# A recommender with field attention: another order inside TensorE's slot, the store by Pool, sums three slots later, twins in thirds

### What does this kernel compute?

```python
emb = emb_tables[arange(26), sparse_idx]            # (16384, 26, 64), fp32
att = emb
for l in range(3):                                  # heads of 32
    q, k, v = (split_heads(att @ W[l]) for W in (Wq, Wk, Wv))
    attn = softmax(q @ k^T)
    att = relu(merge_heads(attn @ v) + att @ Wres[l])
h = relu(concat(X[:, 26:], emb.flat) @ dnn_W1 + dnn_b1)    # (1677 -> 256)
h = relu(h @ dnn_W2 + dnn_b2)                              # (256 -> 128)
logit = relu(X @ lin_W + lin_b) + concat(att.flat, h) @ out_W
return sigmoid(logit)
```

### What was edited?

- In TensorE's slot, the transposes, the dense products, the second dense layer and the final sums move from behind output and scores to between residual and output.
- The result's store is issued by Pool instead of SyncE, at the start of Pool's pass, and its landing is waited for after the gathers.
- VectorE sums a weighed chunk seven slots after its unit instead of four.
- The twins are copied in three parts (fields 0-7, 8-15, 16-25 of the gathered ones) instead of two, the four DMAs of the last part in two slots.

```diff
-EARLY_TWINS = 8
-EARLY_SLOT, LATE_SLOT = 15, 17
+TWIN_FROM = (0, 4, 8, TWINS)
+TWIN_SLOTS = ((13, 13, 13, 13), (15, 15, 15, 15), (17, 17, 19, 19))
...
-WEIGH, FINAL_SLOT, SIGMOID_SLOT = 4, 8, 9
+WEIGH, FINAL_SLOT, SIGMOID_SLOT = 7, 8, 9
...
 # SyncE, slot
-                i, there = turn(it, s, EARLY_SLOT, ahead=1)
-                if there:
-                    wait(sp, x0_ready, i * GROUPS + EARLY_TWINS // 2)
...
+                for k, slots in enumerate(TWIN_SLOTS):
+                    part = slice(TWIN_FROM[k], TWIN_FROM[k + 1])
+                    for d, at in enumerate(slots):
+                        i, there = turn(it, s, at, ahead=1)
+                        if there:
+                            e, t = divmod(d, 2)
+                            if d == 0:
+                                wait(sp, x0_ready, i * GROUPS + (part.stop + 1) // 2)
+                                sp.sem_inc(sp_cleared, 1)
+                                wait(sp, dnn_done, i)
+                                sp.sem_inc(sp_cleared, 1)
+                            sp.dma_start(x_dnn[halves[t], part, e, :],
+                                         by_field[halves[e], 2 * part.start + t:2 * part.stop:2, :]).then_inc(twin_loaded[k], 16)
...
                 i, there = turn(it, s, SIGMOID_SLOT, ahead=-1)
                 if there:
-                    wait(sp, result_ready, i + 1)
-                    sp.sem_inc(sp_cleared, 1)
-                    sp.dma_start(out[i], result[:, :]).then_inc(stored, 16)
...
 # Pool
+            def store(it):
+                wait(pool, result_ready, it + 1)
+                pool.sem_inc(cleared, 1)
+                pool.dma_start(out[it], result[:, :]).then_inc(stored, 16)
+
+            def is_stored(it):
+                pool.wait_ge(stored, (it + 1) * 16)
+                pool.sem_inc(result_free, 1)
...
-            with pool.Fori(2, ITERATIONS) as it:
+            gather(2, False, True)
+            for c in range(4, CHUNKS):
+                weigh(0, c)
+            with pool.Fori(3, ITERATIONS) as it:
+                store(it - 3)
                 gather(it, False, True)
+                is_stored(it - 3)
                 for c in range(4, CHUNKS):
                     weigh(it - 2, c)
...
 # TensorE, slot: order q/k products, values, residual, then
-    output (o_ps), scores (s_ps), transposes, dense products, second layer, final sums
+    transposes, dense products, second layer, final sums, output (o_ps), scores (s_ps)
...
 # VectorE
-                    wait(dve, stored, (i + 1) * 16)
+                    wait(dve, result_free, i + 1)
```

More of the change, by code:

```diff
@@ L136, in interacting_attention_recommender @@
         x0_ready = sem("x0_ready")
-        early_loaded = sem("early_loaded")
-        late_loaded = sem("late_loaded")
+        twin_loaded = [sem(f"twin_loaded{k}") for k in range(3)]
         qk_done, qk_ready = sem("qk_done"), sem("qk_ready")
@@ L157, in interacting_attention_recommender @@
         denom_ready, result_ready = sem("denom_ready"), sem("result_ready")
-        stored = sem("stored")
+        stored, result_free = sem("stored"), sem("result_free")
         cleared, sp_cleared, pe_cleared = (sem(n) for n in ("cleared", "sp_cleared", "pe_cleared"))
@@ L281, in slot @@
                         sp.dma_start(x_all[:, :, :], xt[i + 1]).then_inc(x_all_loaded, 16)
-            sp.sem_inc(stored, 16)
             over_slots(sp, slot)
             sp.wait_ge(idx_loaded, 16 * (ITERATIONS + 1))
-            sp.wait_ge(stored, 16 * (ITERATIONS + 1))
         @block.gpsimd
@@ L332, in gather @@
                             ).then_inc(gathered[g], 16)
+            def store(it):
[5 more added lines that the diff above has]
+                pool.sem_inc(result_free, 1)
+            pool.sem_inc(result_free, 1)
             gather(0, True, False)
             gather(1, False, False)
-            with pool.Fori(2, ITERATIONS) as it:
+            gather(2, False, True)
[3 more added lines that the diff above has]
+                store(it - 3)
                 gather(it, False, True)
+                is_stored(it - 3)
                 for c in range(4, CHUNKS):
                     weigh(it - 2, c)
+            store(ITERATIONS - 3)
+            is_stored(ITERATIONS - 3)
             for it in range(ITERATIONS - 2, ITERATIONS):
@@ L342, in _ @@
                     weigh(it, c)
+                store(it)
+                is_stored(it)
         @block.tensor
@@ L395, in slot @@
                                       start=True, stop=False, skip_group_check=True)
[L398 to L422, removed]
                 for g in range(GROUPS):
@@ L445, in slot @@
                             pe.wait_ge(dnn_w_loaded, DNN_LOADS)
-                            wait(pe, early_loaded, (i + 1) * 64)
                             wait(pe, x_den_loaded, (i + 1) * 16)
                             wait(pe, h2_ready, i)
-                        if k == EARLY_TWINS // PER_SLOT:
-                            wait(pe, late_loaded, (i + 1) * 64)
+                        for part in range(3):
+                            if k == TWIN_FROM[part] // PER_SLOT:
+                                wait(pe, twin_loaded[part], (i + 1) * 64)
                         for product in range(PER_SLOT * k, PER_SLOT * k + PER_SLOT):
@@ L488, in slot @@
                     last.then_inc(final_done, 1)
+                i, u, n, there = unit(it, s)
+                if there:
+                    wait(pe, v_ready, n + 1)
+                    wait(pe, pt_landed[u // 2 % 2], i * (UNITS // 4 * 64) + (u // 4 + 1) * 64)
+                    for g in range(QUADS):
+                        t, at = divmod(g, QUADS // SETS)
+                        for b in range(BLOCKS):
+                            e, h = divmod(b, HEADS)
+                            last = pe.matmul(o_ps[quads[b ^ (t * HEADS)], t, at * QCOLS:(at + 1) * QCOLS],
+                                             v_sb[u % VSLOTS][:, e, g, HD * h:HD * h + HD],
+                                             pt_bd[u // 2 % 2][:, :, u % 2, g * BLOCKS + b, 0:FIELDS], start=False, stop=True,
+                                             skip_group_check=True)
+                    last.then_inc(o_done, 1)
+                i, u, n, there = unit(it, s + SCORE)
+                if there:
+                    wait(pe, k_landed[u // 2 % 2], i * (UNITS // 4 * 64) + (u // 4 + 1) * 64)
+                    wait(pe, sub_done, n)
+                    for p in range(CHUNK):
+                        g, a = divmod(p, 4)
+                        queries = qk_sb[:, u % QSLOTS, :, :].rearrange("p k n -> p (k n)")[:, p * FIELDS:p * FIELDS + FP]
+                        last = pe.matmul(s_ps[quads[a], 0, g * QCOLS:(g + 1) * QCOLS], queries,
+                                         k_bd[u // 2 % 2][:, :, u % 2, p * FIELDS:(p + 1) * FIELDS], start=True, stop=True)
+                    last.then_inc(s_done, 1)
             over_slots(pe, slot)
@@ L553, in slot @@
                         if g == 0:
-                            wait(act, early_loaded, i * 64)
-                            wait(act, late_loaded, i * 64)
+                            for k in range(3):
+                                wait(act, twin_loaded[k], i * 64)
                         act.activation(by_field[:, fields, :].rearrange("p f n -> p (f n)"), td_ps[:, 0, 0:wide], ACT.Copy)
```

### What does the profiler show before the change?

One profiled execution on the slowest core, in us unless ns is written; L12 is line 12 of the kernel. 1 busy time (PEld: TensorE's weight loads), 2 busy tenths in 40 slices (PEclk: granted clock), 3 DMA queues, 4 the chain that ended last, 5 costly groups with the idle time before them and its releaser, 6 DMA issues.

```text
span 8346.7 us, 417934 instructions
## 1 busy us (share of the span) xinstructions
PE 6984.7 (84%) x178304; PEld 4832.2 (58%) x178304; DVE 5370.9 (64%) x9929; ACT 4112.3 (49%) x7361; POOL 3787.1 (45%) x3912
## 2 busy tenths in 40 slices
PE   5888888888888888888888888888888888888888
PEld 3555555555555555555555655555555555555555
DVE  4666666666666666666666666666666666666666
ACT  3455454454554545545445454454554544545444
POOL 6453443534535445344354453544534445344350
PEclk9999999999999999999999999999999999999999
DMA  4455554554545545455455554554545545555454
GB/s 104 112 126 116 118 123 111 122 118 117 122 111 124 121 110 127 114 120 121 112 122 118 117 122 111 123 121 110 126 111 118 122 113 123 121 115 124 110 123 102
DMA packets 741694, 981.27 MB, mean 118 GB/s; under 512 B 173609, under 2 KB 588598, under 8 KB 740150
## 3 DMA queue, kind: packets, MB, share of 16 engines
q1 hardware_dynamic: 633654, 846.79, 43.1%
q0 software_dynamic: 106496, 109.26, 6.5%
HBM read 116.47 MB, written 0.07 MB: 14 GB/s over the span
## 4 chain that ended last, share of the span: by engine, by line
POOL 27%; PE 23%; issue 16%; SPq 14%; DMA 11%; ACT 4%; DVE 3%; POOLq 0%; ACTq 0%; DVEq 0%
POOL rows L329 24%; SPq L227 9%; DMA k_bd<-qk_sb 8%; PE s_ps L420 5%; PE qk_ps L362 4%; PE o_ps L406 4%; PE td_ps L456 4%; SPq L239 4%; POOL weighed L304 3%; DMA pt_bd<-pt_sb 3%; ACT qk_sb L507 3%; PE v_ps L380 2%; PE o_ps L394 1%; SPq L250 1%; PE td_ps L435 1%
## 5 line engine op out<-in xcount | busy, mean ns | idle before, releaser
L329 POOL DMA_INDIRECT rows<-in_table,idx_now x3328 | 3200.6, 962 | 1201.0 <-issue 943.7
L591 DVE TENSOR_REDUCE row_max<-s_ps 128x16 f32<-128x416 f32 x1536 | 905.1, 589 | 2241.4 <-PE s_ps L420 2177.5
L420 PE MATMUL s_ps<-k_bd,qk_sb 128*32 128x104 f32 x49152 | 1510.7, 263 | 767.5 <-DMA k_bd<-qk_sb 613.6
L500 ACT ACTIVATE e_sb<-e_sb 128x416 f32<-128x416 f32 x1536 | 846.0, 551 | 2410.7 <-DVE e_sb L593 2372.6
L420 PEld LDWEIGHTS s_ps<-k_bd,qk_sb 128*32 128x32 f32 x49152 | 1215.6, 113 | 906.8 <-DMA k_bd<-qk_sb 724.8
L362 PE MATMUL qk_ps<-x,w_k 64*64 64x416 f32 x6144 | 1491.2, 562 | 259.3 <-issue 148.7
L406 PE MATMUL o_ps<-pt_bd,v_sb 128*32 128x104 f32 x49152 | 1489.6, 260 | 163.4 <-DMA pt_bd<-pt_sb 113.2
L380 PEld LDWEIGHTS v_ps<-w_v,x 64*64 64x64 f32 x49152 | 1083.6, 141 | 757.6 <-issue 756.7
L406 PEld LDWEIGHTS o_ps<-pt_bd,v_sb 128*32 128x32 f32 x49152 | 1118.1, 111 | 682.1 <-issue 620.0
L365 PE MATMUL qk_ps<-x,w_q 64*64 64x416 f32 x6144 | 1490.8, 563 | 0.0
L507 ACT ACTIVATE qk_sb<-qk_ps 128x832 f32<-128x832 f32 x1536 | 1318.7, 859 | 329.2 <-PE qk_ps L365 296.6
(11 more groups left out here) (42 smaller groups left out, 3909.5 us busy)
## 6 DMA issues: line engine op xcount, KB each, us to landing
pt_bd<-pt_sb SPq DMA_DIRECT2D x3072, 128.0 KB
k_bd<-qk_sb SPq DMA_DIRECT2D x3072, 104.0 KB
x_dnn<-by_field SPq DMA_DIRECT2D x256, 256.0 KB
rows<-in_table,idx_now POOLq DMA_INDIRECT x3328
x_dnn<-by_field SPq DMA_DIRECT2D x256, 160.0 KB
x_all<-in_xt SPq DMA_DIRECT2D x64, 39.0 KB
idx_in<-in_idx SPq DMA_DIRECT2D x65, 26.0 KB, 1.8
w_emb<-in_w SPq DMA_DIRECT2D x2, 832.0 KB
```

Of the source, the lines that this page charges most:

```text
L329: pool.indirect_dma_start(out=rows[:, f, half], out_offset=None, in_=table, in_offset=bass.IndirectOffsetOnAxis(ap=idx_now[:, 2 * f + e:2 ...
L420: last = pe.matmul(s_ps[quads[a], 0, g * QCOLS:(g + 1) * QCOLS], queries, k_bd[u // 2 % 2][:, :, u % 2, p * FIELDS:(p + 1) * FIELDS], star ...
```

### How fast was the old version?

| | before |
|---|---|
| time, median of 3 | 8321.69 us (8304.11 to 8333.36) |
| profiled execution: its time | 8348.46 us |
| its span | 8346.7 us |
| TensorE (PE) busy | 6984.7 us, 84% |
| TensorE weight loads (PEld) busy | 4832.2 us, 58% |
| VectorE (DVE) busy | 5370.9 us, 64% |
| ScalarE (ACT) busy | 4112.3 us, 49% |
| Pool busy | 3787.1 us, 45% |
| granted TensorE clock, mean | 0.942 |

### Did it help?

| | before | after |
|---|---|---|
| time, median | 8321.88 us (8304.11 to 8333.36) | 7812.81 us (7808.48 to 7826.91) |
| span of the profiled execution | 8346.7 us | 7813.3 us |
| PE busy | 6984.7 us, 84% | 6819.2 us, 87% |
| granted TensorE clock, mean | 0.942 | 0.965 |

The account below looks back on a forecast made before the run. It took TensorE, busiest but stalling for others, as the bound: 8322 - 350 - 110 - 50 - 40 - 170 + 180 = 7782 us, stated as 7850 us since the slow clock may stay; range 7620 to 8220 us.

Parts of the forecast that it names:

- the ring through the key copy: TensorE's order: dense work leaves the loop of q/k products, ScalarE's eviction, SyncE's issues, key copy and scores; 350 us off.
- VectorE no longer blocks on a chunk: VectorE's late sums: it stops waiting for chunks Pool hasn't weighed; 110 of TensorE's 144.7 us waiting for the subtraction go.
- The twins' thirds fall in slots without key issues: Twin copies in three parts: their slots have no key issues, so nothing gained or lost.
- The store by Pool: SyncE's queue: the wait for the result, 412.1 us, leaves from ahead of the slot-10 key copies; 50 us off.
- Fewer stalls give back 170 us of clock: TensorE's clock: stalls are followed by half clock, so fewer stalls should give back 170 us.
- The waits for x add 180 us: TensorE before the next q/k products: scores alone cover ScalarE's eviction of x, in 16 slots a pass; 180 us added.
- The pt_bd waits: TensorE's waits on pt_bd, 113.2 us before: they shrink by 40 us.

### Why was the prediction right or wrong?

The time of 7813 us lies in the range forecast (7620 to 8220 us, likeliest 7850), but that owes much to luck: the sum gave 350 us to the new order, which brought next to nothing, 110 us to the late sums, which brought 287 us alone, and nothing to the twins' thirds, which brought 228 us. Added one after the other to the kernel before, by the ratios, the late sums brought 287 us, the store by Pool cost 26 us (within the noise), the thirds brought 228 us, and the order 16 us (within the noise).

**What the main cause was.** The late sums. VectorE summing a weighed chunk seven slots after its unit instead of four, alone in the kernel before, brought the time from 8320 to 8032 us; set back to four in the changed kernel, some 430 of the 509 us were lost (8249 us, ratio 0.9909). They matter since Pool closed a ring over the whole pass: the load of the indices in slot 10, 52 gathers at 0.96 us and 0.3 us between them, the weighed chunks, VectorE's sums of them in slots 20 to 27, TensorE's remaining slots up to the next slot 10, and the indices again. In one pass of the kernel before, Pool went through its work in 82 us and then stood 49 us for the next indices, 131 us in all. Four multiplications more on Pool in each pass, 218 us in all, made the kernel before 218 us slower, although Pool showed 2934.5 us of waiting for its indices; in the changed kernel they cost about 33 us. A sum three slots later takes three slots out of that ring.

**"The new order takes the dense work out of the ring through the key copy: 350 us off."** This step failed. The key waits, TensorE's for the copy of the keys, did fall (613.6 to 225.1 us), but the new order alone gained 22 us, and the changed kernel with the old order took 7829 us (ratio 0.9412 against 0.9393), no difference that can be told. In the kernel before, the pass was as long as Pool's ring, and much of the waiting taken away elsewhere stood up again in slots 25 and 26, where VectorE waits for its chunk (slot 25: 6.69 us before, 8.19 with the new order alone). With the late sums in, the key waits fell by 180 us through the thirds (555.0 to 374.6 us) and by 150 us through the order (374.6 to 225.1 us), and the order's part went into the waits for x (37.2 to 214.5 us).

**"VectorE no longer blocks on a chunk: 110 of 144.7 us off."** The mechanism was right in part, its size was not: 287 us alone and some 430 us at the end. The 144.7 us count only what TensorE's list put down to the subtraction. The step also left out the ring through Pool's gathers and indices, which the chain of work that ended last showed with Pool at 27% of the span.

**"The twins' thirds fall in slots without key issues: nothing."** Wrong. The slots are as said, but the keys are issued in the next slot, right behind the twins. With the twins in two parts again, the changed kernel took 134 us more (7978 us, ratio 0.9554 against 0.9393); added to late sums and store, the thirds brought 228 us. Behind four copies of 256 KB the keys landed 8.0 us after their first issue, as the median, where 5.2 us is usual; in one such slot the scores waited 4.34 us for them, and TensorE then ran at a granted 0.50 (1.2 GHz). Under the old order slot 17 took 9.6 us with two parts and 4.8 us with three. With the first of two parts sent in slot 13 the long slot was number 15, 9.77 us: what counts is the bytes in front of the keys, not when the dense products' operand lands. The Trainium skill, "DMA: Bandwidth & Descriptors", section "Queues, rings and completion order", has it that on each DMA engine the descriptors of one issuer's ring are consumed in ring order; by that rule the key copies' descriptors are taken up only after those of the megabyte. The trace agrees, with keys that land 2.7 us late; it would also agree with DMA engines that are simply full (their share was 0.86), and no run tells the two apart.

**"The store by Pool: 50 us off."** Not seen: late sums and store together took 8073 us (0.9686, interval 0.9655 to 0.9717), the late sums alone 8032 us (0.9655, interval 0.9627 to 0.9682). By this run SyncE's 412.1 us of waiting for the result held nothing up that sets the time. Neither the store alone in the kernel before nor the changed kernel without it was run.

**"Fewer stalls give back 170 us of clock."** Met in size, as busy time: TensorE's fell from 6984.7 to 6819.2 us, 165 us, with the same work, at a mean clock of 0.965 for 0.942. It is 6875.9 us with the late sums alone, and 6813.8 us in the changed kernel with the old order, so the order had no part in it. How much of it came off the kernel's time isn't shown. The Trainium skill, "TensorE: Matmul & The Clock Gate", section "Part 1: The HAM clock gate (the "warmup" mystery)", tells of an idle and a busy level, 1.2 and 2.4 GHz, set by how busy the array has been; the trace agrees, with 0.50 granted right after a stall of 4.3 us and 0.99 some 5 us later.

**"The waits for x add 180 us."** Right in size: 49.8 to 214.5 us, 165 us. They came as 423 waits of 0.51 us, 6.6 in a pass, where 16 in a pass at 0.37 us, less what the key waits absorb, had been reckoned. The pt_bd waits shrank by 32 us, where 40 us were forecast.

So the sum came out near (7782 us) because what was wrongly booked to the order was about what the sums' ring and the twins really held. Such a sum over single waits can come out near and still credit parts that bring nothing.

### What carries over to other kernels?

A wait that disappears is worth only what the longest ring leaves over, and an engine that idles for a third of each pass for its next start can still be on that ring. Lengthening the suspected engine by a known amount tells it in one run: paid in full, it is on the ring. And large copies on the queue that also feeds the critical ones are best cut small: four of 128 KB right ahead of the keys cost far less here than four of 256 KB. Putting them where no critical copy follows, or on another queue, was not tried.

### What did the runs show of the hardware?

- Large copies delay small ones issued right behind them on the same queue beyond their own issue: after four of 256 KB, the issue of four key copies took 3.9 us for 2.6 us, as the median, and they landed 8.0 us after it began, for 5.2 us; one such stretch had a DMA share of 0.86. Behind four of 128 KB they landed after 5.2 us. Whether the queue or the DMA engines' load makes the delay was not tried.
- The same multiplication of 128x416 on Pool took 0.88 us with both operands from the small weight tile and 1.10 us with one from the large x tile. Why was not tried.
